# Banded attention: the masks of the scores written into the score banks by VectorE and ScalarE instead of by a TensorE product

## What was changed

In the banded layer, the mask is no longer written by a product. When VectorE has read the maxima of round r from its bank, it waits for that reduction and copies the mask (bfloat16, repeated four times) into the same bank, for round r + 2; ScalarE does the same in the turned banks after its second exponential. TensorE waits for the copy (`mk`, `mkt`) instead of the reader, and its products add onto what lies in the bank. Only the first two rounds of the first sequence still open with the product, and no mask is laid after the last two rounds of the last sequence. The opening of the second turned round of the next sequence moves behind the first's products. `FILL` goes from 3 to 6 for this layer. The causal layer keeps its order.

```diff
--- before.py
+++ after.py
@@ -48,7 +48,7 @@
 LEAD = 4
 
 
-FILL = {"A0": 2, "A1": 3}
+FILL = {"A0": 2, "A1": 6}
 
 
 def positive(value):
@@ -249,7 +249,6 @@
         s_set = sem("setup_dve")
         s_constp = sem("const_pool")
         s_consta = sem("const_act")
-        s_constd = sem("const_dve")
         s_w1h = sem("w1_high")
         s_w1l0 = sem("w1_low_first")
         s_w1l = sem("w1_low")
@@ -264,11 +263,13 @@
         NAMES = {
             "F0": "ln dln rstd xn0 xn tr xt xh xl0 xl lgt dch dlg ex cwt cwts yb up sg h dn acc",
             "S": "wsc wh wl ah pads wv",
-            "A": "ln dln rstd xn xb tr xt xh xl qk hi qk16 v vs s mt mx mn qm st pf pl vl pv at atT atS pj acc rec",
+            "A": "ln dln rstd xn xb tr xt xh xl qk hi qk16 v vs s mt mx qm st pf pl vl pv at atT atS pj acc rec",
             "F1": "ln dln rstd xn tr xt lgt dch oh cnt ntT incl sl ohT eidp eid scat idld unused idf xld0 xld1 trx xh xl up sg h trh hT dn y idt put0 put1 back0 back acc",
         }
 
-        by_kind = {kind: {s: sem(f"{kind}_{s}") for s in NAMES["A" if kind[0] == "A" else kind].split()}
+        ONLY = {"A0": "mn", "A1": "mk mkt"}
+        by_kind = {kind: {s: sem(f"{kind}_{s}")
+                          for s in (NAMES["A" if kind[0] == "A" else kind] + " " + ONLY.get(kind, "")).split()}
                    for kind in sorted(set(phases))}
         attn = [n for n, kind in enumerate(phases) if kind[0] == "A"]
 
@@ -289,6 +290,18 @@
             done = max(done, upto)
 
         NPV = {"A0": 8, "A1": 8}
+
+        def mask_onto(bank):
+
+            return PS[:, bank, :].rearrange("p (g k) -> p g k", g=G)
+
+        def mask_rows(which):
+
+            return masksb[:, which, :].unsqueeze(1).broadcast_to([P, G, P])
+
+        def more_rounds(i, r, NR):
+
+            return not (isinstance(i, int) and i == NB - 1 and r >= NR - 2)
 
         def x_ready(eng, n):
 
@@ -716,6 +729,9 @@
                         if positive(i * NR + (r - 1)):
                             act.wait_ge(s["pl"], i * NR + (r - 1))
                         act.activation(prob[:, r % 2, :, :], sc, ACT.Exp).then_inc(s["pf"], 1)
+                        if not causal and more_rounds(i, r, NR):
+                            act.wait_ge(s["pf"], i * NR + (r + 1))
+                            act.activation(mask_onto(2 + r % 2), mask_rows(3), ACT.Copy).then_inc(s["mkt"], 1)
 
                     def step(item):
                         prev, now, nxt, nn = (item(ahead) for ahead in (-1, 0, 1, 2))
@@ -1074,6 +1090,9 @@
                         dst = mtmp[:, kb, :, c] if causal and qt == 1 else mpad[:, qt, :, c, M_SLOT]
                         dve.tensor_reduce(dst, PS[:, r % 2, :].rearrange("p (g k) -> p g k", g=G), AX.X, ALU.max,
                                           negate=True).then_inc(s["mx"], 1)
+                        if not causal and more_rounds(i, r, NR):
+                            dve.wait_ge(s["mx"], i * NR + (r + 1))
+                            dve.tensor_copy(mask_onto(r % 2), mask_rows(2)).then_inc(s["mk"], 1)
 
                     def with_maxima(i, par, qt):
 
@@ -1407,10 +1426,15 @@
                         qt, kb, c = rounds[r]
                         if r == 0:
                             pe.wait_ge(s["qk16"], i * 4 + 4)
-                        if positive(i * NR + (r - 1)):
-                            pe.wait_ge(s["mx"], i * NR + (r - 1))
-                        if not causal or qt == kb:
-                            masked(r % 2, 0 if causal else 2)
+                        if causal:
+                            if positive(i * NR + (r - 1)):
+                                pe.wait_ge(s["mx"], i * NR + (r - 1))
+                            if qt == kb:
+                                masked(r % 2, 0)
+                        elif positive(i * NR + (r - 1)):
+                            pe.wait_ge(s["mk"], i * NR + (r - 1))
+                        else:
+                            masked(r % 2, 2)
 
                     def scores(i, par, r):
 
@@ -1436,10 +1460,15 @@
                         qt, kb, c = rounds[r]
                         if r in (0, 4):
                             pe.wait_ge(s["qm"], i * 2 + (qt + 1))
-                        if positive(i * NR + (r - 1)):
-                            pe.wait_ge(s["pf"], i * NR + (r - 1))
-                        if not causal or qt == kb:
-                            masked(2 + r % 2, 1 if causal else 3)
+                        if causal:
+                            if positive(i * NR + (r - 1)):
+                                pe.wait_ge(s["pf"], i * NR + (r - 1))
+                            if qt == kb:
+                                masked(2 + r % 2, 1)
+                        elif positive(i * NR + (r - 1)):
+                            pe.wait_ge(s["mkt"], i * NR + (r - 1))
+                        else:
+                            masked(2 + r % 2, 3)
 
                     def scores_turned(i, par, r):
 
@@ -1575,8 +1604,11 @@
                                 turn_maxima(nxt[0], 0)
                         if nxt:
                             turned_open(*nxt, 0)
-                            turned_open(*nxt, 1)
+                            if causal:
+                                turned_open(*nxt, 1)
                             scores_turned(*nxt, 0)
+                            if not causal:
+                                turned_open(*nxt, 1)
                             scores_turned(*nxt, 1)
                             turn_maxima(nxt[0], 1)
                         if now:
```

## What the kernel has to compute

```python
def _L1_attn_ref(x, Wqkv, bqkv, Wout, bout):
    H = 16; WIN = 64; pads = 32; C = 64            # head width d = 8
    N = S // C; L = C + WIN - 1
    qkv = (x @ Wqkv.T + bqkv).reshape(B, S, 3, H, d).transpose(2, 0, 3, 1, 4)
    q, k, v = (qkv[0], qkv[1], qkv[2])
    kp = jnp.pad(k, ((0, 0), (0, 0), (pads, pads), (0, 0)))
    vp = jnp.pad(v, ((0, 0), (0, 0), (pads, pads), (0, 0)))
    idx = jnp.arange(N)[:, None] * C + jnp.arange(L)[None, :]
    kb = kp[:, :, idx, :]; vb = vp[:, :, idx, :]
    qc = q.reshape(B, H, N, C, d)
    scores = jnp.einsum('bhncd,bhnld->bhncl', qc, kb) / np.sqrt(d)
    band = (j >= c) & (j < c + WIN)
    scores = jnp.where(band, scores, -jnp.inf)
    attn = jax.nn.softmax(scores, axis=-1)
    o = jnp.einsum('bhncl,bhnld->bhncd', attn, vb).reshape(B, H, S, d)
    return o.transpose(0, 2, 1, 3).reshape(B, S, D) @ Wout.T + bout
```

## The kernel as it stood

| | |
|---|---|
| time, median of 3 | 946.29 us (945.5 to 956.17) |
| the profiled execution: its time, its span | 952.25 us, 950.5 us |
| TensorE products busy, share of the span | 769.4 us, 81% |
| VectorE busy | 507.8 us, 53% |
| ScalarE busy | 396.6 us, 42% |
| GpSimd busy | 414.6 us, 44% |
| granted TensorE clock, mean | 0.862 of full speed |
| from 725 to 750 us (banded layer): TensorE, VectorE, ScalarE, GpSimd busy | 24.26, 15.96, 14.51, 11.96 us of 25 |
| granted clock from 725 to 750 us | 1.00 |

### Profiler output for the unedited kernel

The page is one execution under the profiler, slowest core; times in us unless marked ns, Lnnn a source line. Parts: engine busy times, 40 slices in busy tenths (PEclk is TensorE's granted clock), DMA queues, the critical chain, the costliest instruction groups (busy, mean ns, idle before and its releaser), DMA issues.

```text
span 950.5 us, 22292 instructions
## 1 busy us (share of the span) xinstructions
PE 769.4 (81%) x8058; PEld 594.2 (63%) x8059; DVE 507.8 (53%) x1410; ACT 396.6 (42%) x739; POOL 414.6 (44%) x488
## 2 busy tenths in 40 slices
PE   5998969999999979996407885699989997418884
PEld 4787746666676567785406774477767775406763
DVE  4778766677766157778512332656645552403331
ACT  4544316677666534441103332245545552103331
POOL 2445225477666524401561444134534453243555
PEclk9999977799999569998558999679979995559998
DMA  9411100000000010001111111000000001021220
GB/s 313 162 46 70 65 1 2 2 2 2 0 1 2 2 67 23 1 1 67 59 55 28 37 39 54 14 1 3 2 3 3 2 3 46 12 45 27 29 35 8
DMA packets 27494, 31.72 MB, mean 33 GB/s; under 512 B 10905, under 2 KB 21282, under 8 KB 27154
## 3 DMA queue, kind: packets, MB, share of 16 engines
q1 hardware_dynamic: 15824, 24.06, 7.7%
q0 software_dynamic: 5072, 4.68, 2.4%
q10 hardware_dynamic: 6514, 1.81, 0.9%
HBM read 21.77 MB, written 9.21 MB: 33 GB/s over the span
## 4 chain that ended last, share of the span: by engine, by line
PE 63%; DVE 13%; issue 9%; ACT 6%; POOL 4%; DMA 2%; DVEq 1%; POOLq 0%; ACTq 0%
PE PS L1394 6%; PE PS L1308 5%; PE PS L1240 5%; PE PS L1401 4%; PE PS L1241 4%; PE PS L1242 4%; PE PS L1627 4%; PE PS L1485 3%; PE PS L1481 3%; POOL xs_dram L556 3%; PE PS L1423 3%; PE PS L1629 2%; ACT big L790 2%; PE PS L1628 2%; PE PS L1429 2%
## 5 line engine op out<-in xcount | busy, mean ns | idle before, releaser
L537 POOL TENSOR_TENSOR big<-stage,big 128x512 f16<-128x512 f32 x160 | 183.9, 1166 | 140.5 <-ACT stage L718 140.2
L714 ACT ACTIVATE big<-PS 128x512 f16<-128x512 f32 x160 | 96.1, 601 | 46.4 <-PE PS L1458 30.2
L449 POOL TENSOR_TENSOR rstd<-ve,halfpow 128x4 f32<-128x4 f32 (+1 forms) x32 | 28.9, 904 | 179.9 <-DVE ve L1045 65.6
L1075 DVE TENSOR_REDUCE mpad<-PS 128x4 f16<-128x512 f32 x96 | 66.7, 697 | 73.0 <-PE PS L1429 60.5
L718 ACT ACTIVATE stage<-PS 128x512 f32<-128x512 f32 x160 | 96.5, 603 | 2.9 <-POOL big L537 2.9
L1394 PE MATMUL PS<-masksb,identb 128*128 128x512 bf16 x256 | 94.8, 418 | 3.4 <-DVE mpad L1075 0.9
L1308 PE MATMUL PS<-w,big 128*128 128x128 f32 x576 | 80.8, 284 | 10.2 <-DVE big L983 10.2
L1308 PEld LDWEIGHTS PS<-w,big 128*128 128x128 f32 x576 | 73.4, 195 | 21.8 <-DVE big L983 18.1
L700 ACT ACTIVATE stage<-PS 128x512 f16<-128x512 f32 x64 | 38.8, 606 | 112.8 <-PE PS L1242 58.9
L947 DVE SCALAR_TENSOR_TENSOR residual<-PS,cw,residual 128x128 f32<-128x128 f32 x288 | 80.5, 342 | 5.9 <-PE PS L1308 5.9
L983 DVE SCALAR_TENSOR_TENSOR big<-PS,b,big 128x512 f32<-128x512 f32 x72 | 54.0, 750 | 43.9 <-ACT big L664 43.3
(11 more groups left out here) (225 smaller groups left out, 1776.2 us busy)
## 6 DMA issues: line engine op xcount, KB each, us to landing
stage<-in_w SPq DMA_DIRECT2D x8, 512.0 KB, 4.2
last_row<-in_w_last SPq DMA_DIRECT2D x8, 512.0 KB, 4.0
q<-xs_dram SPq DMA_DIRECT2D x46, 64.0 KB, 1.9
xs_dram<-mpad SPq DMA_DIRECT2D x10, 256.0 KB, 3.4
v<-in_w SPq DMA_DIRECT2D x1, 2048.0 KB, 8.8
big<-in_wqk SPq DMA_DIRECT2D x2, 512.0 KB, 5.3
out_x<-residual SPq DMA_DIRECT2D x1, 1024.0 KB, 3.9
stage<-in_w ACTq DMA_DIRECT2D x1, 896.0 KB, 8.6
```

The costliest lines, as they stand in the source:

```text
L537: pool.tensor_tensor(prob16[1][:, at_r, :, :], prob[:, r % 2, :, :], prob16[0][:, at_r, :, :], ALU.subtract).then_inc(s["pl"], 1)
L714: act.activation(prob16[0][:, (NR * par + r) % 8, :, :], sc, ACT.Exp)
L1075: dve.tensor_reduce(dst, PS[:, r % 2, :].rearrange("p (g k) -> p g k", g=G), AX.X, ALU.max, negate=True).then_inc(s["mx"], 1)
```

## Timing with the edit

Run time went up by 6.8%.

The changed kernel takes 1007.1 us (median of 4, 1000.6 to 1014.4) against 945.9 us: ratio 1.068, 95% interval 1.055 to 1.081.

What follows compares the result with a forecast made beforehand. TensorE was taken to set the pace in the eight rounds, waiting for VectorE and ScalarE between sequences. About +0.8 us a sequence, times eight, gave +7 us on 946.3: 953 us, range 937 to 967.

Steps and rivals of the forecast that it cites:

- idle time on TensorE might cost clock: Banded layer: idle TensorE may also cost granted clock, which the added fills counter; no size given.
- The sum: Banded attention, per sequence: -0.9 us on TensorE, +1 to +2.5 of new waits, about +0.8; times eight, +7 us.
- The three passes of ScalarE a round: Each round gives ScalarE a third pass, 5.6 us more per sequence, making about 20 us of 21.9.
- the copy at 0.60 us: ScalarE's mask copy was taken to cost 0.60 us, like an exponential, plus 0.1 for its wait on the exponential.
- the late exponentials: Between sequences, four copies stand ahead of or between key and value evictions, so the next exponentials start about 2 us late.
- the wait of round 2: Round 2 waits for its banks because the exponentials start about 2 us late.
- The new waits: Waits added by the change in the banded attention: +1 to +2.5 us a sequence.
- The fills' 1.7 us: 18 more fills per sequence on TensorE; three take 0.29 us, so 1.7 us added.
- VectorE's copy: VectorE's copies, 0.65 us by the reduction's 0.70, fit into the rounds, but the last delays its chain by 0.6 us.
- The forecast way to the other side: ScalarE catches up in rounds 4 to 7, without exponentials there; TensorE keeps its 1.7 us in all sequences: 935 us.

## Afterwards

### Why the prediction was wrong

The forecast was no change within 2%, 953 us; measured were 1007 us.

**The main cause is the granted clock.** In the banded layer it fell from 0.94 to 0.55 of full speed, mostly the lower of TensorE's two levels, 1.2 instead of 2.4 GHz, and a sequence went from 21.9 to 30.5 us. With the mask products put back on TensorE, beside all copies and six fills, the clock was 0.92 and the time 970.7 us, 1.035 of the kernel before instead of 1.068, in spite of 3.5 us more work a sequence. At full clock that kernel took 24.6 us a sequence. The changed kernel, which has the same copies and fills and 3.5 us less work, took 30.5. So at least 6 of the 8.6 us lost a sequence are the clock's: the change took 3.5 us of work off TensorE, and most of the full clock went with it.

**The step that failed** is the last one behind the sum: that idle time on TensorE might cost clock, "which the added fills counter". The sum (0.9 us gained, 1 to 2.5 us of new waits a sequence) stood in full-clock prices and gave the clock no term. The fills did not counter it: with the copies in place and the products gone, three fills in place of six gave the same clock (0.54 against 0.55) and 20 us less time (1.038 of the kernel before against 1.068). Under half clock each of the added fills costs 0.19 us and not 0.10. The forecast looked at idle time alone as the clock's enemy, and never asked whether the masks were themselves what kept the clock up.

**It takes two things together.** With six fills a round throughout, taking away the products alone (no mask and no copy at all) gave 1.024 of the kernel before and a clock of 0.75 in the layer; adding the copies alone, beside the products, gave 1.035 and 0.92; doing both, which is the change, gave 1.068 and 0.55; doing neither, 1.009 and 0.95. With ScalarE's copies undone and its masks back as products, while VectorE went on copying, the time was 952.6 us (1.011) and the clock 0.93, so ScalarE's half did the harm; whether by its copies or by its missing products that run can't say.

**What makes the clock fall is open.** In the changed kernel it rises between the rounds of two sequences, or at the start of the next ones, and is lost within about 1 us after TensorE has waited, in round 2, for ScalarE's two exponentials and copy. It looks as if the wait did it, but the wait is not needed and not enough: such waits were 0.19 us long in some sequences and 1.18 us in others, with the same fall behind them; in the kernel with no mask and no copy the clock fell at the same place with no wait at all (TensorE busy 4.00 us of 4), and elsewhere held at full through a wait of 1.18 us. Nor are the products a guarantee: with copies, products and three fills it was half for 22 us of unbroken work.

**What was right.** The three passes of ScalarE a round, the copy at 0.60 us, the late exponentials and the wait of round 2 are all in the trace as forecast. The exponentials were about 1 us late and not 2: the first behind the evictions began 3.7 us after the value products (755.42 to 759.10 us), and 2.7 us before the change (744.66 to 747.40 us). The new waits were forecast as 1 to 2.5 us a sequence; with copies and products at full clock they cost 1.5 us at three fills (23.4 against 21.9 us) and 1.0 at six (24.6 against 23.6). The fills' 1.7 us at full clock was measured too (23.6 against 21.9 us). VectorE's copy took 0.695 us where 0.65 had been assumed, and had room. The forecast way to the other side, 935 us with ScalarE catching up in rounds 4 to 7 (eight times 1.7 us would make it 933), didn't occur: ScalarE has the room there, but the wait comes in round 2, ahead of it.

The Trainium skill, in "TensorE: Matmul & The Clock Gate", Part 1, says that "the default state is throttled, and activity releases the throttle". If activity is read as the recorded busy time, these traces don't agree: the changed kernel shows TensorE busy 25.00 us of 25 from 625 to 650 us at a granted clock of 0.50, the kernel before 25.00 of 25 from 750 to 775 us at 1.00. What the chip takes for activity no run here shows.

Not tried: ScalarE's copies without their wait (a third turned bank, say), the turned products left out without ScalarE's copies, and VectorE's copies with three fills.

### What to carry to other kernels

Before you take work off TensorE, find out whether its clock hangs on that work: read the granted clock stretch by stretch, also where the engine is recorded busy throughout, and price every term at both levels. Unread fills are no safe substitute: here three more a round left the clock where it was and cost 20 us. When a mask or an addend can be laid by another engine, look for one that has room at that point. Laid by VectorE alone it did no harm to the clock here, but with six fills it brought no gain either (1.011 of the kernel before). And when the clock falls behind a wait, look for a stretch with the same work and no wait before you blame the wait.

### What the runs showed of the hardware

- A TensorE that is recorded busy without a break can stay at half clock: 21.00 of 21.00 us at 0.50 in the changed kernel, 33.00 of 33.00 us at 0.50 with no masks, 22.00 of 22.00 us at 0.50 with copies, products and three fills. In the kernel before it had the full clock at the same record:

```profile
750.00:775.00 25.00, 25.00 (x495) 18.62 (x489) 13.00 (x21) 13.26 (x26) 12.06 (x11) 1.00 0.01 3
```

- In the changed kernel the clock fell behind waits of 0.19 to 1.18 us. With no masks it fell at 661.7 us with no wait (4.00 us busy of 4.00), and kept full through a wait of 1.18 us at 679 us. With products, copies and six fills, 1.9 us of idle time left it at 1.00 over a whole sequence (22.66 us busy of 24.57). With products, copies and three fills it fell three times in mid-layer (at about 675, 726 and 753 us).
- A copy of 512 bfloat16 columns from SBUF into a PSUM bank as float32 takes 0.695 us on VectorE and 0.601 us on ScalarE, about what they take to read such a bank (0.696 and 0.595 us).
